# A decoder layer on one core: statistics, row one-hots and final sums moved between engines

### Which function is being tuned?

```python
x = x + attention(layernorm(x))      # causal, one head, 4 sequences of 256 rows, width 256; layernorms, softmax
h = layernorm(x)
# layer 2: each row goes to one of 4 experts, min(id // 3125, 3)
x = x + (silu(h @ ctx[e].T) * (h @ ctx[e].T)) @ ctx[e].T
h = layernorm(x)
# layer 3: each row goes to its best 2 of 12 experts
top_w, top_i = top_k(softmax(h @ gate_w.T), 2); top_w /= sum(top_w)
x = x + sum_k top_w[k] * ((silu(h @ w1[e_k].T) * (h @ w3[e_k].T)) @ w2[e_k].T)
```

### What was edited?

- The statistics of the last two tiles ahead of layer 3 are computed on ScalarE (a sum, a scaled copy, a squared difference), in place of VectorE's `bn_stats` and `bn_aggr`; the other late statistics come one tile earlier in VectorE's order.
- The 16 row one-hots of layer 3 are made by VectorE (11, before 13), ScalarE (3, each by `Abs` and `Relu`) and GpSimd (2, before 3).
- The subtraction of the two best logits moves from VectorE to GpSimd, ahead of layer 3's first gathers. The `iota` of `first_row` on GpSimd moves to just ahead of layer 2's first gathers, behind a wait for the tile experts of layer 2.
- At the end of layer 3, the transposes of the last two tiles are taken by turns with the second products, not both first.
- In 3 of the 8 final sums, ScalarE scales the first result and GpSimd adds the residual; VectorE's order of the rest is changed.
- TensorE's filler matmuls around the routing of layer 3 change in number. Some semaphores are merged.

```diff
-    POOL_ROWS = 3
+    POOL_ROWS = 2
+    ACT_ROWS = 3
...
             for b in range(B):
                 inverse_roots_in(b)
-            pool.iota(first_row[:, :], pattern=[[P, TOPK * NT]], base=0, channel_multiplier=0,
-                      allow_small_or_imprecise_dtypes=True).then_inc(s_const, 1)
             pool.memset(upto_bf[:, :], 0.0).then_inc(s_fill, 1)
             pool.wait_ge(s_fill, 6)
@@ -463,8 +465,10 @@
                                pattern=[[1, P]], channel_multiplier=-1).then_inc(s_const, 1)
             for b in range(BH):
                 inverse_root(2, b)
-            pool.wait_ge(R2.s_table, 1)
             pool.wait_ge(R2.s_ready, 1)
+            pool.wait_ge(R2.s_experts, 1)
+            pool.iota(first_row[:, :], pattern=[[P, TOPK * NT]], base=0, channel_multiplier=0,
+                      allow_small_or_imprecise_dtypes=True).then_inc(s_const, 1)
...
             pool.wait_ge(R3.s_table, 1)
+            pool.tensor_tensor(gap[:, :], top_val[:, :, 0], top_val[:, :, 1], ALU.subtract).then_inc(s_weight, 1)
             pool.wait_ge(R3.s_ready, 1)
             route_by_slot(X3, range(X3.deep))
             pool.wait_ge(R3.s_ready, 2)
             route_by_slot(X3, None)
+            for b in range(1, B):
+                t = b * TB + TB - 1
+                pool.wait_ge(s_scaled, b)
+                pool.tensor_tensor(out_sb[:, t, :], y3_sb[:, 0, t, :], x2_sb[:, t, :], ALU.add).then_inc(s_mix_pool, 1)
...
-                for c in range(C if R is R2 else C - POOL_ROWS):
+                for c in range(C if R is R2 else C - POOL_ROWS - ACT_ROWS):
...
             for t in late:
-                late_stats(t)
+                if t < late[TB]:
+                    late_stats(t)
                 best_two(t)
-                if t == late[TB]:
+                if t == late[TB - 1]:
                     late_variance(BH)
...
             late_shift(BH)
-            late_variance(B - 1)
+            dve.wait_ge(s_late_act, 3 * TB)
+            dve.tensor_scalar(vareps[:, 3, NT - TB:NT], late_squares[:, :], 1.0 / D, EPS, ALU.mult, ALU.add).then_inc(s_var[3], 1)
             n = choice_ranks(1)
             late_shift(B - 1)
             dve.wait_ge(s_const, 11)
             slot_rows(R3, n)
             choice_tables()
-            dve.tensor_tensor(gap[:, :], top_val[:, :, 0], top_val[:, :, 1], ALU.subtract).then_inc(s_gap, 1)
-            dve.wait_ge(s_gap, 1)
-            dve.tensor_tensor(gap[:, :], gap[:, :], rstd[:, 3, :], ALU.mult).then_inc(s_gap, 1)
+            dve.wait_ge(s_weight, 1)
+            dve.tensor_tensor(gap[:, :], gap[:, :], rstd[:, 3, :], ALU.mult).then_inc(s_weight, 1)
             expert_vector(X3)
-            dve.wait_ge(s_tanh, 1)
+            dve.wait_ge(s_weight, 3)
             for k in range(TOPK):
-                dve.tensor_scalar(top_w[:, k, :], half_tanh[:, :], 0.5 - k, 0.5, ALU.mult, ALU.add).then_inc(s_topw, 1)
-            for b in range(B):
-                ts = range(b * TB, (b + 1) * TB)
+                dve.tensor_scalar(top_w[:, k, :], half_tanh[:, :], 0.5 - k, 0.5, ALU.mult, ALU.add).then_inc(s_weight, 1)
+            def first_choice(b, i):
+                t = b * TB + i
                 dve.wait_ge(s_y3_in[0][b], 16)
+                dve.scalar_tensor_tensor(out=out_sb[:, t, :], in0=y3_sb[:, 0, t, :], scalar=top_w[:, 0, t:t + 1],
+                                         in1=x2_sb[:, t, :], op0=ALU.mult, op1=ALU.add).then_inc(s_mix, 1)
+            def second_choice(b, i):
+                t = b * TB + i
+                dve.wait_ge(s_y3_in[1][b], 16)
                 if b == 0:
-                    dve.wait_ge(s_topw, TOPK)
-                for t in ts:
-                    dve.scalar_tensor_tensor(out=out_sb[:, t, :], in0=y3_sb[:, 0, t, :], scalar=top_w[:, 0, t:t + 1],
-                                             in1=x2_sb[:, t, :], op0=ALU.mult, op1=ALU.add).then_inc(s_mix, 1)
-                dve.wait_ge(s_y3_in[1][b], 16)
-                for t in ts:
-                    dve.wait_ge(s_mix, t + 1)
-                    dve.scalar_tensor_tensor(out=out_sb[:, t, :], in0=y3_sb[:, 1, t, :], scalar=top_w[:, 1, t:t + 1],
-                                             in1=out_sb[:, t, :], op0=ALU.mult, op1=ALU.add).then_inc(s_sum, 1)
+                    dve.wait_ge(s_mix, i + 1)
+                elif i == 0:
+                    dve.wait_ge(s_mix, TB + b)
+                else:
+                    dve.wait_ge(s_mix_pool, b)
+                dve.scalar_tensor_tensor(out=out_sb[:, t, :], in0=y3_sb[:, 1, t, :], scalar=top_w[:, 1, t:t + 1],
+                                         in1=out_sb[:, t, :], op0=ALU.mult, op1=ALU.add).then_inc(s_sum, 1)
+            dve.wait_ge(s_weight, 3 + TOPK)
+            for i in range(TB):
+                first_choice(0, i)
+            for i in range(TB):
+                second_choice(0, i)
+            for b in range(1, B):
+                first_choice(b, 0)
+                if b > 1:
+                    second_choice(b - 1, 1)
+                second_choice(b, 0)
+            second_choice(B - 1, 1)
...
-                    if known is None or 2 <= known <= blk.tiles:
+                    if known is None or 2 <= known <= blk.tiles + (1 if blk is X3 else 0):
                         product_transposed(i, m, known)
-                    if known == blk.tiles:
+                    if known == blk.tiles and blk is X2:
...
+            last = range(NT - TB, NT)
+            for t in last:
+                act.activation(h3_sb[:, t, :], x2_sb[:, t, :], ACT.Copy, accum_out=late_sums[:, t - last[0]:t - last[0] + 1]).then_inc(s_late_act, 1)
+            for n, t in enumerate(last):
+                act.wait_ge(s_late_act, n + 1)
+                act.activation(meanvar[:, 3, t, 0:1], late_sums[:, n:n + 1], ACT.Copy, scale=1.0 / D).then_inc(s_late_act, 1)
+            for n, t in enumerate(last):
+                act.wait_ge(s_late_act, TB + n + 1)
+                act.activation(h3_sb[:, t, :], x2_sb[:, t, :], ACT.Square, bias=meanvar[:, 3, t, 0:1], scale=-1.0,
+                               accum_out=late_squares[:, n:n + 1]).then_inc(s_late_act, 1)
             for t in range(NT // 2, NT):
                 third_norm(t)
             act.wait_ge(R3.s_slots, 2)
             act.activation(R3.at_tile[:, :, 0, :], R3.at_tile[:, :, 2, :], ACT.Copy, scale=iota_part[:, 0:1]).then_inc(R3.s_payload, 1)
-            act.wait_ge(s_gap, 2)
-            act.activation(half_tanh[:, :], gap[:, :], ACT.Tanh, scale=0.5).then_inc(s_tanh, 1)
+            own = R3.C - POOL_ROWS - ACT_ROWS
+            for n in range(ACT_ROWS):
+                act.activation(row_gap[:, n, :], iota_bf[:, :], ACT.Abs, bias=R3.row_of[:, own + n:own + n + 1], scale=-1.0).then_inc(R3.s_rows_act, 1)
+                act.wait_ge(R3.s_rows_act, 2 * n + 1)
+                act.activation(R3.at_row[:, own + n, :], row_gap[:, n, :], ACT.Relu, bias=R3.carry[:, 0:1], scale=-1.0).then_inc(R3.s_rows_act, 1)
+            act.wait_ge(s_weight, 2)
+            act.activation(half_tanh[:, :], gap[:, :], ACT.Tanh, scale=0.5).then_inc(s_weight, 1)
             expert_scalar(X3)
+            act.wait_ge(s_weight, 3 + TOPK)
+            for b in range(1, B):
+                t = b * TB + TB - 1
+                act.wait_ge(s_y3_in[0][b], 16)
+                act.activation(y3_sb[:, 0, t, :], y3_sb[:, 0, t, :], ACT.Copy, scale=top_w[:, 0, t:t + 1]).then_inc(s_scaled, 1)
...
-                own = R.C - POOL_ROWS
+                own = R.C - POOL_ROWS - ACT_ROWS
                 pe.wait_ge(R.s_payload, 2)
                 for c in range(R.C):
                     if c < own:
                         pe.wait_ge(R.s_rows, c + 1)
+                    elif c < own + ACT_ROWS:
+                        pe.wait_ge(R.s_rows_act, 2 * (c - own + 1))
                     else:
-                        pe.wait_ge(R.s_rows_pool, c - own + 1)
+                        pe.wait_ge(R.s_rows_pool, c - own - ACT_ROWS + 1)
...
-                    if known is None or 2 <= known <= blk.tiles:
+                    if known is None or 2 <= known <= blk.tiles + (1 if blk is X3 else 0):
                         product_transpose(i, m, known)
-                    if known == blk.tiles:
+                    if known == blk.tiles and blk is X2:
...
-                stay_warm(bank[4], 4 if t < NT // 2 else 2)
+                stay_warm(bank[4], 4 if t < NT // 2 else 1)
                 if t % (NT // 2) > 0:
                     gate(t - 1)
                 if (t + 1) % (NT // 2) == 0:
                     gate(t)
+            stay_warm(bank[6], 10)
             choice_counts()
-            stay_warm(bank[6], 30)
+            stay_warm(bank[6], 32)
             choice_table()
             stay_warm(bank[6], 22)
             pe.wait_ge(s_w3rd, 16 * 2)
```

(30 more changed lines are left out.)

### What does the profiler show before the change?

The page is one execution under the profiler, slowest core; times in us unless marked ns, Lnnn a source line. Parts: engine busy times, 40 slices in busy tenths (PEclk is TensorE's granted clock), DMA queues, the critical chain, the costliest instruction groups (busy, mean ns, idle before and its releaser), DMA issues.

```text
span 181.6 us, 3306 instructions
## 1 busy us (share of the span) xinstructions
PE 151.4 (83%) x889; PEld 118.9 (65%) x889; DVE 109.9 (60%) x433; ACT 68.8 (38%) x196; POOL 96.2 (53%) x117
## 2 busy tenths in 40 slices
PE   7799989986899999998599699999999898893000
PEld 5689868864688887797477367777777566562000
DVE  4555777878655554957894366555666555551184
ACT  0547737181366656433230023334333322342000
POOL 6423010147677777640344777777777777766000
PEclk9999999999999999999879999999999999999555
DMA  6899999223623335334130343333333334422595
GB/s 202 275 429 435 387 303 203 85 77 100 195 72 112 98 109 169 120 102 150 40 116 17 103 115 93 116 106 97 99 107 116 81 107 107 116 87 88 186 331 205
DMA packets 13008, 27.49 MB, mean 151 GB/s; under 512 B 2296, under 2 KB 9472, under 8 KB 12480
## 3 DMA queue, kind: packets, MB, share of 16 engines
q1 hardware_dynamic: 8320, 15.35, 25.2%
q0 software_dynamic: 3936, 10.75, 19.2%
q10 hardware_dynamic: 736, 1.19, 1.8%
HBM read 18.76 MB, written 8.52 MB: 150 GB/s over the span
## 4 chain that ended last, share of the span: by engine, by line
PE 54%; DVE 13%; POOL 11%; DMA 11%; issue 6%; ACT 1%; SPq 1%; DVEq 0%; POOLq 0%; ACTq 0%
PE bank L1110 40%; POOL y_rows L437 5%; DMA y_rows<-rows_out,r_dest 4%; POOL rows_in L430 4%; PE bank L1272 3%; PE bank L1186 3%; DMA y_sb<-y_rows 2%; PE bank L1283 2%; DMA xh_sb<-y_rows 2%; DMA rows_in<-h_rows,r_src 2%; PE bank L1292 2%; DVE x_sb L587 1%; DMA x_sb<-in_x 1%; PE bank L1147 1%; DVE x_sb L975 1%
## 5 line engine op out<-in xcount | busy, mean ns | idle before, releaser
L437 POOL DMA_INDIRECT y_rows<-rows_out,r_dest x41 | 40.9, 998 | 14.2 <-issue 9.8
L430 POOL DMA_INDIRECT rows_in<-h_rows,r_src x33 | 32.4, 983 | 16.2 <-issue 8.1
L1110 PE MATMUL bank<-w_sb,rowsT 128*128 x108 | 33.7, 435 | 0.9 <-DVE rowsT L789 0.6
L802 DVE TENSOR_TENSOR prod_sb<-silu_sb,bank 128x160 f32<-128x160 f32 (+1 forms) x41 | 14.5, 354 | 29.3 <-ACT silu_sb L1066 29.3
L1072 ACT ACTIVATE rows_out<-bank 128x256 f32<-128x256 f32 x41 | 15.8, 384 | 29.2 <-PE bank L1110 15.2
L1066 ACT ACTIVATE silu_sb<-bank 128x160 f32<-128x160 f32 (+1 forms) x41 | 13.6, 332 | 32.0 <-PE bank L1110 31.9
L1110 PEld LDWEIGHTS bank<-w_sb,rowsT 128*128 128x128 f32 x108 | 18.4, 190 | 5.6 <-issue 1.3
L785 DVE COPY rowsT<-bank 128x256 f32<-128x256 f32 x39 | 16.5, 422 | 7.3 <-PE bank L1272 6.9
L1110 PE MATMUL bank<-w2a_sb,prodT 128*128 x54 | 18.1, 418 | 2.5 <-ACT prodT L1056 2.1
L1121 PE MATMUL bank<-warm_bf 128*128 128x256 bf16 x122 | 18.3, 308 | 1.2 <-DVE warm_bf L493 1.2
L1110 PE MATMUL bank<-ctx_sb,rowsT 128*128 x56 | 14.7, 385 | 1.9 <-DVE rowsT L785 1.1
(11 more groups left out here) (194 smaller groups left out, 269.7 us busy)
## 6 DMA issues: line engine op xcount, KB each, us to landing
w_sb<-in_w_t SPq DMA_DIRECT2D x1, 3840.0 KB, 16.6
y_sb<-y_rows SPq DMA_DIRECT2D x8, 256.0 KB, 4.5
w2a_sb<-in_w_lo_t SPq DMA_DIRECT2D x1, 1536.0 KB, 23.3
y_sb<-in_w_hi_t SPq DMA_DIRECT2D x4, 384.0 KB, 21.9
ctx_sb<-in_ctx_t SPq DMA_DIRECT2D x1, 1024.0 KB, 6.3
h_rows<-xn_sb SPq DMA_DIRECT2D x4, 256.0 KB, 2.7
xh_sb<-y_rows SPq DMA_DIRECT2D x8, 128.0 KB, 2.8
h_rows<-h_sb SPq DMA_DIRECT2D x4, 256.0 KB, 2.3
```

The source lines that it names most:

```text
L430: pool.indirect_dma_start(out=blk.rows[j % blk.deep], out_offset=None, in_=blk.src[j * len(blk.src) // blk.tiles], in_offset=bass.Indirect ...
L437: pool.indirect_dma_start(out=blk.dst, in_=rows_out[:, j % 4, :], in_offset=None, out_offset=bass.IndirectOffsetOnAxis(ap=blk.routing.dest ...
L802: dve.tensor_tensor(prod_sb[:, m % 2, 0:blk.width], silu_sb[:, m % 2, 0:blk.width], bank[2 + m % 2][:, factor0:factor0 + blk.width], ALU.m ...
L1110: ins = pe.matmul(dst, a, c, start=(k == 0), stop=(k == len(lhs) - 1))
```

### How long did it take before?

| item | value |
|---|---|
| time, median of 3 runs | 184.27 us |
| profiled execution: its own time / its span | 183.34 / 181.6 us |
| busy share of TensorE matmul, VectorE, ScalarE, GpSimd | 83%, 60%, 38%, 53% |
| between 102 and 132 us: GpSimd | 24 indirect DMA instructions, 22.99 us busy |
| gap that GpSimd shows between two such instructions | 0.30 us |
| granted TensorE clock, 90 to 98 us / 98 to 102 us | 0.82 / 1.00 |
| the last statistics on VectorE (two tiles) in all: two passes of 0.41, aggregation 0.24 | 87.30 and 89.32 us among their starts |
| final sums on VectorE | 16 instructions, 476 to 478 ns median, starts 172.0 to 178.6 us |
| reading back of results | 8 transfers of 256 KB, issued 169.1 to 172.6 us, 2.8 to 5.2 us from issue to landing |

### What happened to the run time?

Run time went up by 1.9%.

The changed kernel takes 187.49 us (median of 4 runs, 186.98 to 189.65), the kernel before 184.14 us beside it (median of 4). The ratio is 1.0193, with a 95% interval from 1.0117 to 1.027. It is slower by 3.4 us, where 2 us of gain were forecast. The medians in this document are over all executions of a kernel, while the ratios leave out the few that ran over 1.5% longer than the kernel's fastest one at a lower granted clock.

A forecast was written before the change was run, and what follows sets the result against it. Layer 3's routing was taken as bound by VectorE, layer 3 itself by GpSimd's instruction stream. Gains of 0.6 + 0.4 + 0.4 + 0.6 = 2.0 us took 184.27 to 182.3 us, range 181.0 to 184.0 us.

The forecast's parts named there:

- The final sums: End of layer 3: about eight instructions left after the last transfer wait, in place of ten; 0.6 us gain.
- The strongest way to the other side: ScalarE's late statistics eat both gains ahead of the first gather, GpSimd's slow additions hold the last sum: 184.6 us.
- The routing of layer 3: Ahead of layer 3's first gather, bound by VectorE: gains of 0.6, 0.4 and 0.4 us, bringing the end forward about equally.
- the statistics: Layer 3 routing: two passes of 0.41 us each leave VectorE; 0.6 us of gain counted, not the full 1.0.
- two row one-hots fewer on VectorE: Layer 3 routing: 2 x 0.19 = 0.38 us less on VectorE, GpSimd's and ScalarE's shares hidden; counted as 0.4 us.
- an earlier start of the first gather: Layer 3: work ahead of it on idle GpSimd may shorten its start, up to 0.7 us; 0.4 us counted.
- the forecast wait of VectorE for them: Layer 3 routing: ScalarE's six statistics instructions end at about 89 us, so VectorE waits; gain 0.6 us, not 1.0.
- The transposes and second products of layer 3's last two tiles by turns: End of layer 3: next to last result 0.2 us earlier, but GpSimd's last two scatters stay 1.28 us apart: 0.
- Layer 2, counted as 0: Start of layer 2: no gain, as its first gather waits for a store of rows.

The follow-up runs named there:

- the repeat: The changed kernel run once more with no edit: 187.14 us, ratio 1.0159 to the kernel before.

### Why was the prediction wrong?

The change came out at 187.49 us against 184.14 us, where 182.3 us was forecast. The final sums carried 4.6 us of the 5.2 us between forecast and result: a cost of 4.0 us in place of a gain of 0.6 us.

**The main cause.** GpSimd ends its program with a DRAIN, and the program is over only when that has ended. In all eight traces of this study, before and after included, it ended 6.8 us after GpSimd's last instruction; the table shows five. Before the change that instruction was the last scatter, and 14 us of reading back, sums and stores followed it. The change made it the third shared addition, 1.1 us ahead of the end of the last sum, so the DRAIN ended 3.4 us after the last store had been seen. A memset of 0.10 us near that place, with all sums on VectorE, turned a kernel 0.85 us faster than the kernel before beside it (183.13 against 183.98 us) into one 2.1 us slower (186.57 against 184.45 us). With the sums put back on VectorE the changed kernel took 183.13 us in place of 187.14 us, and the shared sums alone took the kernel before from 184.45 to 188.18 us.

| kernel | GpSimd's last instruction ends | DRAIN ends | difference |
|---|---|---|---|
| before | scatter, 167.56 us | 174.3 us | 6.8 us |
| changed | addition, 180.61 us | 187.4 us | 6.8 us |
| changed, sums on VectorE, with a late memset | memset, 177.17 us | 184.0 us | 6.8 us |
| before, with shared sums alone | addition, 178.79 us | 185.6 us | 6.8 us |
| changed, with one shared sum | addition, 175.67 us | 182.5 us | 6.8 us |

**The step that failed: the final sums, counted as 0.6 us of gain.** The prediction reasoned that about eight sums would be left on VectorE behind the last wait in place of ten. Two things were wrong. The cost of GpSimd working late was put at nothing; the prediction had asked only whether its additions would hold the last sum. And VectorE's sums are slower beside the additions: a sum of 0.47 us took 0.93 to 0.98 us beside one, so each of the three saved a sum that takes 0.40 us of VectorE's time and lengthened another by 0.47 us. The Trainium skill, in "SBUF — State Buffer", section "Who interferes with whom", states that a VectorE instruction with two inputs in SBUF contends with a GpSimd instruction that reads SBUF. The traces agree, with 0.93 to 0.98 us for 0.47 us.

From the start of the last scatter to the end of the last sum the fully shared form took 13.2 to 14.1 us in four traces, and VectorE alone 12.45 to 12.8 us in three. In the repeat of the changed kernel the last sum came 0.8 us later than with the sums on VectorE. VectorE's own time in the sums accounts for 0.4 us of that (6.9 and 6.5 us), and longer waits for the transfers read back for the other 0.4 us (1.31 and 0.92 us). Whether sharing caused these waits is not shown; a single shared sum came with waits of 1.49 us. So where 0.6 us of gain were forecast, the shared sums cost 4.0 us: 3.4 us behind the last sum by the DRAIN, and up to 0.8 us by later sums.

**The strongest way to the other side** was named as late statistics on ScalarE and additions that hold the last sum, at 184.6 us. The last sum did come 0.8 us later, about half of it by VectorE's time beside the additions; the late statistics did not happen. The sign came out wrong through the DRAIN, which was in neither.

**The routing of layer 3 was right in sum, in part by luck.** It was counted as 0.6 us for the statistics, 0.4 us for two row one-hots fewer on VectorE and 0.4 us for an earlier start of the first gather. From the end of layer 2's last addition to the first gather it is 13.19 us before and 11.71 us after, 1.5 us less, and 1.0 to 1.5 us less in the five other traces with this routing. By parts: to the first step of the ranks (the tile counts, read from PSUM) 5.15 and 4.26 us, so the last statistics gave 0.9 us (0.7 us in the repeat), because ScalarE finished before VectorE needed them and the forecast wait of VectorE for them didn't come; from the first row one-hot to the copy of the table 2.95 and 2.75 us, so 0.2 and not 0.4 us; from the copy to the first gather 1.22 and 0.82 us, so the gather started 0.4 us sooner, with GpSimd's subtraction just ahead of it. The one-hots gave less, because in the repeat of the changed kernel ScalarE's three (each an absolute value and a rectifier, 0.72 us) end at 95.5 us and VectorE's eleven at 95.2 us: ScalarE became the last. No run changes one of these parts alone, or TensorE's filler matmuls, which changed with them, so the causes of the parts are read from the timeline and not shown apart. One part was undersized and one oversized, and the errors offset each other.

**The transposes and second products of layer 3's last two tiles by turns, counted as 0, cost up to 0.3 us.** The last two scatters start 1.28 us apart before and 1.56 us after (in all six traces with the turns), as the last tile's copy for its second product now waits behind ScalarE's copy of the result ahead of it. I had taken 1.28 us as fixed by GpSimd's stream. From the first gather to the last scatter it is 68.81 us before and 68.76 us in the first trace of the changed kernel, but 68.95 to 69.06 us in the five further traces with the same turns, and 68.72 us in the kernel before with the shared sums alone.

**Layer 2, counted as 0, was right.** With GpSimd's iota and wait ahead of layer 2 put back as before, the changed kernel took 187.54 us, beside 187.14 us without that edit, within the scatter of both.

All parts but the shared sums together took 183.13 us, 0.9962 of before (0.993 to 0.9994), a gain of 0.7 us where these terms summed to 1.4 us. In that kernel's trace the routing is 1.5 us shorter, the stretch to the last scatter 0.2 us longer, and the stretch to the last sum 0.4 us longer with the same sums on the same engine, as VectorE waited 0.92 us for transfers in place of 0.55 us. The trace with the late memset shows nearly the same stretch to the last sum (12.8 us). Whether the change causes these 0.4 us stays open.

### What carries over to other kernels?

Before work is given to GpSimd near the end, look at when its last instruction ends now: here its closing DRAIN needs 6.8 us, which is free only as long as the last store lands later than that. Additions of two tensors in SBUF moved to GpSimd beside VectorE's own bring nothing where each lengthens one of VectorE's by as much as it saves, as here 0.47 us against 0.40 us. And where the last wait of a program names an engine that has long been done, the closing instructions of all engines tell which one was late.

### What did the runs show of the hardware?

- GpSimd's closing DRAIN took 6.9 to 8.6 us, while those of the other engines that compute took 0.4 to 1.0 us and SyncE's 7 ns. It ended equally long after GpSimd's last instruction whatever that was: 6.8 us behind a memset of 128 x 2 values that ran 11 us after the last scatter, and 6.8 us behind the scatter itself. The Trainium skill says, in "PSUM — Partial Sum Buffer", section "Engine vs sequencer instructions", that a drain waits for the engine to go fully idle. The profile shows no GpSimd work in those 6.8 us, so what it waits for stays open.
- Layer 3's first gather, on a GpSimd idle for 1.98 us, started 0.82 us after its row numbers were ready, and 0.42 us after with an instruction of 0.20 us just ahead of it. All six traces with this instruction show 0.42 us, and the kernel before with shared sums alone, which lacks it, 0.82 us again. No run adds the instruction alone. An instruction further ahead, an iota that ended 1.0 us before the first gather of layer 2, left that gather's start about as it was (38.60 and 38.89 us, with and without), where it waits for stored rows to land.
- In one execution of the eight profiled ones TensorE's granted clock fell to 0.50 (1.2 GHz) for 6.8 us at the start of layer 2, after the gathered rows had come 1.0 us later than in the kernel before and TensorE had been idle 1.38 us at a stretch, in place of 0.18 us. This execution took 189.65 us, 2.2 us more than the kernel's median.
- Six of the eight traces also show a granted clock of 0.50 for 3.4 us around the routing of layer 3: from 89.5 and 90.2 us in the two with the old routing, and from 95.7 to 98.6 us in four with the new one. The two traces without it have the new routing too, and it took 11.72 and 11.88 us in them, within the 11.71 to 12.17 us of the four. So the shorter routing doesn't hang on this clock.
